# Attention: where GpSimd's low parts and spread queries stand within a pair of tiles

### Which function is being tuned?

```python
# x: (16, 64, 256), ctx_1024: (16, 1601, 256), 16 heads of 16
q = (layernorm(x) @ Wq + bq).reshape(N, L, H, D)
k = (ctx @ Wk + bk).reshape(N, S, H, D)
v = (ctx @ Wv + bv).reshape(N, S, H, D)
sm = jnp.einsum('nlhd,nshd->nlhs', q, k) / math.sqrt(D)
sm = jax.nn.softmax(sm, axis=1)
attn = jnp.einsum('nlhs,nshd->nlhd', sm, v).reshape(N, L, H * D)
x = x + attn @ Wo + bo
```

### Which lines change?

GpSimd makes the remainders of the pair's chunks, and the spread queries of either of its tiles, after the quarter sum of the odd `g`. Before, they came after the quarter sum of the even `g` (the spread queries after that of their own tile). Where a pair has both, the spread queries come first, as before.

```diff
                 pool.tensor_tensor(quarter[:, g // 2 % 2, :, heads, :], half[:, :, :, 0:L // 4],
                                    half[:, :, :, L // 4:L // 2], ALU.add).then_inc(quarter_ready, 1)
-                if t in (3, 5) and n + 1 < NB:
-                    spread_part(n + 1, (t - 3) // 2)
-                if g % 2 == 0:
+                if g % 2:
+                    for n, t, rows in (tile(g - 1), tile(g)):
+                        if t in (3, 5) and n + 1 < NB:
+                            spread_part(n + 1, (t - 3) // 2)
                     for n, c in splits_of(g // 2):
                         lower_chunk(pool, pool, a, n, c)
```

### What does the profiler show before the change?

The page is one execution under the profiler, slowest core; times in us unless marked ns, Lnnn a source line. Parts: engine busy times, 40 slices in busy tenths (PEclk is TensorE's granted clock), DMA queues, the critical chain, the costliest instruction groups (busy, mean ns, idle before and its releaser), DMA issues. The chain is left out here.

```text
span 1502.9 us, 37283 instructions
## 1 busy us (share of the span) xinstructions
PE 1304.4 (87%) x14432; PEld 1002.2 (67%) x14432; DVE 1220.8 (81%) x1682; ACT 1025.7 (68%) x2143; POOL 1100.9 (73%) x1093
## 2 busy tenths in 40 slices
PE   6799999999999999888677777777778969999995
PEld 5688888888888888664333333333334748888884
DVE  4699999999999999967799999999997615666664
ACT  5567676666666666427899999999995215555552
POOL 1798989898989898734799999999996341444431
PEclk9999999999999999999999999999999889999998
DMA  4115131111111110038560200200000062888884
GB/s 136 53 46 141 46 92 46 46 46 45 46 46 46 46 46 10 2 52 227 100 89 2 47 2 4 45 1 1 1 1 1 15 242 96 308 306 312 307 306 137
DMA packets 106873, 133.16 MB, mean 89 GB/s; under 512 B 43274, under 2 KB 97617, under 8 KB 103256
## 3 DMA queue, kind: packets, MB, share of 16 engines
q1 hardware_dynamic: 96872, 61.61, 17.1%
q0 software_dynamic: 9840, 69.36, 12.9%
HBM read 110.47 MB, written 14.49 MB: 83 GB/s over the span
## 5 line engine op out<-in xcount | busy, mean ns | idle before, releaser
L587 POOL TENSOR_TENSOR half<-prob 128x512 f32<-128x512 f32 x208 | 265.8, 1278 | 63.1 <-ACT prob L624 57.6
L1416 DVE TENSOR_TENSOR state<-ps_u,state 128x1024 f32<-128x1024 f32 x252 | 297.4, 1220 | 7.2 <-POOL state L1279 3.2
L742 DVE TENSOR_REDUCE mx<-ps_s 128x16 fp32r<-128x1024 f32 x208 | 244.2, 1216 | 13.4 <-PE ps_s L676 13.4
L1374 PE MATMUL ps_y<-state,cz 128*32 128x256 f32 x2048 | 247.6, 384 | 1.8 <-DVE zs L1396 1.0
L619 ACT ACTIVATE prob<-ps_s 128x512 f32<-128x512 f32 x208 | 125.5, 603 | 147.9 <-PE ps_s L685 147.9
L1374 PEld LDWEIGHTS ps_y<-state,cz 128*32 128x32 f32 x2048 | 109.0, 110 | 106.0 <-issue 29.6
L1356 PE MATMUL ps_u<-x_rows,b_diag 48*128 48x256 bf16 x1024 | 78.7, 273 | 111.6 <-DVE state L1416 105.5
L1295 ACT ACTIVATE ps_a<-A,dt 128x256 f32<-128x256 f32 x378 | 160.2, 464 | 13.8 <-DVE state L1412 13.7
L592 POOL TENSOR_TENSOR quarter<-half 128x256 f32<-128x256 f32 x208 | 153.8, 740 | 16.3
L1879 POOL DMA_INDIRECT w<-in_we_dram,weight_row x54 | 51.2, 948 | 150.9 <-PE e_ps_y L1940 106.3
L1356 PEld LDWEIGHTS ps_u<-x_rows,b_diag 48*128 48x128 bf16 x1024 | 40.0, 94 | 175.2 <-DVE state L1416 157.2
(11 more groups left out here) (265 smaller groups left out, 3538.2 us busy)
## 6 DMA issues: line engine op xcount, KB each, us to landing
raw<-in_ctxT_dram SPq DMA_DIRECT2D x80, 268.0 KB, 2.8
x_rows<-ssm_x SPq DMA_DIRECT2D x96, 64.0 KB
raw<-in_ctxT_dram SPq DMA_DIRECT2D x16, 261.0 KB, 2.7
b_diag<-blank SPq DMA_DIRECT2D x2, 2048.0 KB, 9.1
slot_rows<-blank SPq DMA_DIRECT2D x1, 3483.0 KB, 15.9
xg<-slot_rows SPq DMA_DIRECT2D x27, 128.0 KB
ssm_x<-xp SPq DMA_DIRECT2D x6, 384.0 KB, 3.4
back<-y_slots SPq DMA_DIRECT2D x8, 256.0 KB, 4.2
```

The costliest lines, as they stand in the source:

```text
L587: pool.tensor_tensor(half[:, :, :, :], prob[:, both, heads, 0:L // 2], prob[:, both, heads, L // 2:L], ALU.add)\
L742: nc.vector.tensor_reduce(mx[:, u % 2, :], ps_s[u % 2][:, :, :].rearrange("p r (x l) -> p (r x) l", l=L), AX_X, ALU.max, negate=True).then ...
L1374: ins = nc.tensor.matmul(ps_y[g][col:col + 32, HALF * hh:HALF * (hh + 1)], m["cz"][:, quad % 2, c0:c0 + 32], state[:, g, hh, n, :], start= ...
L1416: nc.vector.tensor_tensor(h, flat(ps_u[k % 2][:, :, :]), h, ALU.add).then_inc(state_ready, 1)
```

### How long did it take before?

| what | value |
|---|---|
| median of 3 runs | 1504.02 us (1503.89 to 1506.51) |
| profiled execution, its own time | 1504.62 us |
| profiled execution, span | 1502.9 us |
| TensorE busy, 100 to 600 us of the span | 493.8 of 500 us |
| VectorE busy, same stretch | 459.6 us |
| GpSimd busy, same stretch | 447.7 us |
| ScalarE busy, same stretch | 338.2 us |

### What was predicted before the run?

GpSimd's remainder ring was taken to bound the first five pairs, and TensorE, busy 493.8 of 500 us, the middle. 1504 + 10 - 6 = 1508 us, range 1498 to 1515.

### What happened to the run time?

Change in run time: +0.4%.

The changed kernel takes 1509.74 us (median of 14 runs, 1506.37 to 1512.7), the kernel before in the same comparison 1503.58 us. The ratio is 1.004, 95% interval 1.0029 to 1.0052: it is slower, by less than half a per cent. The profiled execution took 1509.46 us, its span is 1507.7 us. All executions compared here were fast ones but for one of 3184.54 us, of the kernel that moves the spread queries alone, and its ratio leaves that one out.

The account below looks back on a forecast made before the run.

Parts of the forecast that it names:

- The first pairs: First five pairs: odd half and quarter sums (2.05 us each) and two spreads (0.4 us) enter the ring; 10 us slower.
- a ring is closed there: First five pairs: remainder, next pair's keys, shifts, exponentials, even sums, next remainder follow in a circle, 7.09 us a round.
- The step that was off: First five pairs: the other engines' work in the ring stays, so nothing hides the added 2.05 us.
- The middle: Remaining pairs: odd quarter about 1.2 us earlier, most of VectorE's 40.4 us wait goes; 6 us faster, TensorE's idle time there.
- The strongest way to the other side: Middle pairs: ring through VectorE's sum sets the pace; 0.2 us in some 85 pairs, 17 us, 1497 us; faster: chance 0.27.
- The sum: Whole kernel: 1504 us plus 10 us in the first five pairs minus 6 us in the middle, 1508 us.

### Why was the prediction right in its direction and where its sizes were off?

**The main cause, shown.** The change makes the kernel slower, 1509.74 against 1503.58 us, because in the first five pairs the remainder that GpSimd makes (the low part `ctxl` of a context chunk) is on the path: the next pair's key products wait for it, and nothing else is there to do. With the changed order in these five pairs alone the kernel took 1517.98 us, about 15.5 us more than before (1502.46 us in that comparison); with it in all other pairs and the old order in the first five it took 1493.2 us, 9.3 us less. The two add up to the measured +6.2 us.

**The first pairs: right, but 15 us and not 10.** The prediction said that a ring is closed there: remainder, key products, shifts (the products by which TensorE takes VectorE's maxima off the scores), exponentials, even sums, next remainder. The odd sums (2.05 us) and twice a spread of queries (0.4 us) would be added to it with nothing to hide them. That is what the trace shows: from even half to remainder 4.61 us instead of 2.05 us in pair 2 (2.02 us of sums, 0.36 us of spread, and 0.18 us because the odd half begins a little later). Over the first four rounds these additions are 9.5 us (2.22 + 2.57 + 2.56 + 2.19, from the starts), and pair 4 lost 1.4 us as a whole: 11 us, against 10 forecast.

The step that was off is that the other engines' work in the ring would stay as it was. It stayed in kind, not in length. TensorE now idles 3.69 us ahead of pair 3's key products instead of 1.37 us, the granted clock of the round falls from 1.00 to 0.84, and the products then follow each other in 0.23 us instead of 0.12 us: at 1.2 instead of 2.4 GHz. From first product to second shift it is 3.09 instead of 1.78 us, and this too is in the ring. The four rounds grew by 13.7 us, 9.5 us of it put in, so about 4.1 us remain. The test put 24 useless products ahead of each of these waits. The clock then stays at 1.00 in four of five rounds, and the rounds sum to 48.20 instead of 52.50 us: 4.3 us back by doing more work. The first four of them are then 9.4 us longer than before the change, about what was put in. The Trainium skill, page "TensorE: Matmul & The Clock Gate", section "What's actually happening", says that the throttled clock is the default and that activity releases it. The granted clocks of these rounds agree: 0.68 to 0.95 with the idleness, 1.00 with the extra products in four of five.

**The middle: right, but 8.7 us and not 6.** The prediction said that VectorE's wait for the odd quarter sum, 40.4 us, would mostly go and that TensorE would let only a part of it come back. The wait fell to 3.0 us, and 8.7 us came back between pair 5 and pair 103 (9.3 us in the run with the old order in the first five pairs). Of the rest, much turned into VectorE waiting for the scores, 30.9 instead of 5.0 us.

The size was off because the term was taken from what TensorE is idle in the middle, 6 us. Between pair 5 and pair 103 its idle time fell by 3.2 us only (14.1 to 10.9 us, all of it ahead of the shifts, for VectorE's maxima). Another 3.7 us lie in the recorded time of the 196 shifts themselves (83.8 to 80.1 us in all, 428 to 409 ns each, the same shape at a granted clock of 1.00 in both), so a part of the hold-up stands in the trace as busy time. Where the last 1.8 us lay stays open. Moving the spread queries alone changed nothing (ratio 0.9997, 0.9986 to 1.0008), so the gain is put down to the remainders, which were not moved by themselves.

**The strongest way to the other side** was that VectorE's ring, not TensorE, sets the pace in the middle, with stalls hidden in overlapping matmuls: 0.2 us in each of 85 pairs and 17 us in all. By the starts of GpSimd's even halves this came true in about half of the pairs. Of the 98 rounds between pair 5 and pair 103, 50 became shorter, by 0.18 us in the mean, 44 stayed within 0.05 us, and 4 became longer by 0.2 us.

**The sum.** 1504 + 10 - 6 = 1508 us was forecast; by the traces it is +15.1 - 8.7 = +6.4 us, and the times have +6.2 us. Each term came out at about one and a half times its forecast, and the errors partly cancelled: that 1508 us lies so near 1509.74 us is in part luck.

### What carries over to other kernels?

A reordering that is right for the steady state can be wrong where the pipeline fills, because there each result is used at once. Look at each stretch's last wait, and give the first rounds their own order: here the kernel with the old order in the first five pairs took 1493.2 us against 1502.46 us of before, while the change throughout took 1509.74 us against 1503.58 us. When a change makes TensorE wait longer, price the products behind the wait at the clock that the rows show after such idleness, not at the one they have now. And a wait that a change removes from an engine that is not the bottleneck comes back only as far as the next engine allows: here 37 us of it went and 8.7 us came back.

### What did the runs show of the hardware?

That the clock's fall would lengthen the ring was not expected. In the kernel with the changed order in the first five pairs alone, two rounds with the same sums put in took 9.31 us at a mean granted clock of 0.95 and 11.09 us at 0.73 (the latter with a spread of 0.36 us more). Filling the wait with 24 products of 256 columns, 3.13 us of work, made the second round shorter, 10.93 to 9.64 us.

The lower clock did not come with every longer wait. In the changed kernel TensorE idled 3.50 to 4.98 us ahead of the key products of the first four rounds, and from the second product on they followed each other in 0.22 to 0.23 us; in the fifth round it had idled 2.32 us, and they followed in 0.12 us. Nor does that idleness alone tell: with the extra products TensorE idled only 1.88 us ahead of the first round's key products, and the granted clock of that round was 0.84 all the same.
